# Two recurrent attention layers: filler products taken out behind the opening, last steps in halves, VectorE operations joined, a new order

**Profile.** One profiled execution on the slowest core, in us unless ns is written; L12 is line 12 of the kernel. 1 busy time (PEld: TensorE's weight loads), 2 busy tenths in 40 slices (PEclk: granted clock), 3 DMA queues, 4 the chain that ended last, 5 costly groups with the idle time before them and its releaser, 6 DMA issues.

```text
span 309.5 us, 6810 instructions; the slowest of 8 cores (306.8 to 309.5 us)
## 1 busy us (share of the span) xinstructions
PE 278.6 (90%) x2533; PEld 178.6 (58%) x2533; DVE 193.0 (62%) x719; ACT 151.8 (49%) x320; POOL 98.1 (32%) x144
## 2 busy tenths in 40 slices
PE   7799999999999889999999999998897799797993
...
DVE  3797698682027995684972536669359927881063
ACT  1332755547453224338347375614755274739910
POOL 6200572858683006528504885002000000000000
PEclk9957999999999999999999999999599659869998
...
GB/s 180 303 202 69 0 3 1 3 3 3 0 2 0 1 3 2 1 2 0 244 32 4 1 3 1 2 1 2 3 259 15 1 0 3 4 2 3 2 2 70
DMA packets 7026, 11.09 MB, mean 36 GB/s; under 512 B 720, under 2 KB 3792, under 8 KB 6992
## 3 DMA queue, kind: packets, MB, share of 16 engines
...
## 4 chain that ended last, share of the span: by engine, by line
PE 67%; ACT 11%; DVE 9%; issue 5%; POOL 3%; DMA 2%; SPq 1%; DVEq 0%; POOLq 0%; ACTq 0%; PEldq 0%
PE bank L1146 13%; PE bank L1202 8%; PE bank L1308 5%; PE bank L1258 4%; ACT probs L644 4%; PE bank L1099 4%; DVE bank L845 4%; PE bank L1114 3%; ACT probs L631 3%; PE bank L1220 3%; POOL key_sum L494 2%; PE bank L1044 2%; PE bank L1277 2%; PE bank L1016 2%; PE bank L1186 2%
## 5 line engine op out<-in xcount | busy, mean ns | idle before, releaser
L845 DVE CUSTOM_DVE_ANT_0 bank<-bank,res 128x128 f32<-128x128 f32 (+3 forms) x256 | 117.4, 523 | 43.1 <-PE bank L1114 31.6
L631 ACT ACTIVATE probs<-bank 128x384 f32<-128x384 f32 (+1 forms) x96 | 43.9, 532 | 23.9 <-PE bank L1146 23.0
L644 ACT ACTIVATE probs<-bank 128x384 f32<-128x384 f32 (+1 forms) x96 | 42.7, 558 | 8.1 <-PE bank L1164 7.9
L480 POOL TENSOR_SCALAR_AFFINE_SELECT probs<-probs 128x256 f32<-128x256 f32 x64 | 24.4, 408 | 46.6 <-ACT probs L631 46.6
L1202 PE MATMUL bank<-probs,v 128*64 128x512 f32 (+3 forms) x256 | 38.1, 439 | 0.2 <-ACT probs L631 0.2
L542 ACT ACTIVATE o<-bank 128x512 f32<-128x512 f32 x24 | 14.6, 606 | 40.9 <-PE bank L1202 28.8
L494 POOL TENSOR_TENSOR key_sum<-key_sum,probs 128x512 f32<-128x512 f32 (+1 forms) x32 | 32.3, 1009 | 2.5
L494 POOL TENSOR_TENSOR key_sum<-probs 128x768 f32<-128x768 f32 x16 | 29.3, 1830 | 1.7
L1202 PEld LDWEIGHTS bank<-probs,v 128*64 128x64 f32 x256 | 16.3, 136 | 19.2 <-issue 17.7
L845 DVE DVE_READ_ACCUMULATOR2_ANT rowmax<- 128x1 f32 x192 | 26.8, 140 | 0.0
L1146 PE MATMUL bank<-q_lead,k_lead 64*128 64x256 f32 (+2 forms) x128 | 25.4, 356 | 1.5 <-ACT probs L631 0.9
...
## 6 DMA issues: line engine op xcount, KB each, us to landing
...
```

What stands on the lines that cost most here:

```text
L480: last = nc.gpsimd.affine_select(pr[:, j], pr[:, j], [[0, 2], [1, P]], ALU.is_ge, 0.0, base=0, channel_multiplier=-1)
L631: nc.scalar.activation(probs0[:, room(i, 2 * p + c), a:b], ps[:, 0:b - a], ACT.Exp, scale=float(D0) ** -0.5).then_inc(drained(name), 1)
L644: nc.scalar.activation(probs1[i][:, j, a:b], ps[:, 0:b - a], ACT.Exp, scale=float(D1) ** -0.5).then_inc(drained(name), 1)
L845: last = v.tensor_tensor_reduce(ps[:, at:at + w], ps[:, at:at + w], R("maskq")[:, T - w:T], 1.0, -3e38, ALU.add, ALU.max, (rowmax0, rowmax ...
```

**Old kernel.**

| what | before |
|---|---|
| time, median of 3 | 311.11 us (310.95 to 311.45) |
| the profiled execution's own time | 311.22 us |
| its span on the slowest core | 309.5 us (cores: 306.8 to 309.5) |
| mean granted TensorE clock of the cores | 0.931 to 0.945 of full speed |
| TensorE busy | 278.6 us, 90% |
| VectorE busy | 193.0 us, 62% |
| ScalarE busy | 151.8 us, 49% |
| GpSimd busy | 98.1 us, 32% |

**Task.**

```python
def reference(...):
    x = L0_attn_x                                   # (16, 512, 128)
    xn = _layernorm(x, axis=-1)
    s = _L0_attn_ref(xn, Wq, Wkv, null_kv, Wout)    # 16 heads of 64, one shared key/value head, a null key, causal
    g = _silu(_L0_ffn_ref(xn, w_gate, w_up, w_down))  # gated, 128 -> 384 -> 128
    x = x + s * g
    xn = _layernorm(x, axis=-1)
    s = _L1_attn_ref(xn, W_qkv, b_qkv, W_proj, b_proj)  # 16 heads of 8, causal
    g = _silu(_L1_ffn_ref(xn, Win, bin_, W1, b1, W2, b2, Wout, bout))  # 64 small nets of 16 units
    x = x + s * g
    return x

def _L1_attn_ref(x, W_qkv, b_qkv, W_proj, b_proj):
    ...
    att = jnp.einsum('bhqd,bhkd->bhqk', q, k) * scale
    att = jnp.where(causal, att, -jnp.inf)
    att = jax.nn.softmax(att, axis=-1)
    out = jnp.einsum('bhqk,bhkd->bhqd', att, v)
    return out.transpose(0, 2, 1, 3).reshape(B, T, C) @ W_proj + b_proj
```

**Modification.** The 20 filler products behind the opening go (`warm.2.60`, `warm.8.69`, `warm.2.59`, `warm.4.65`, `warm.4.63`); in the opening 6 become 8 and stand behind the first transposes. `ORDER` has another order of steps and other banks almost throughout. `att` and `proj` are split into halves of two token blocks, each with its own store, and the bias product of `proj` no longer waits for `att`. VectorE's four small additions or multiplications in `lt`, `v1` and `tr` become one each. The clearing of `q_tops` moves from GpSimd to ScalarE, and GpSimd's other constants move ahead of the first rstd. Some transfers are written with flat patterns.

```diff
 ORDER = steps("""
-    ln.0@0 heat.3.1@0:3 heat.12.0@0:5 warm.6.67@0:2 nx.0@0 cut.0@0 xt.0@0:7 cut.4@0 prep0.0@0:1 kv@0:7 prep0.1@0:2
-    sm.0.0.0@0:70 sm.0.0.1@0:43 sm.0.1.0@0:61 qn@0:5 sm.0.1.1@0:57 cut.1@0 prep0.2@0:4 sm.0.0.2@0:31 sm.0.1.2@0:02
...
-    st.1.1.1@0:7430 nx.1@1 xt.1@1:4 st.1.1.2@0:6507 warm.2.60@0:1 mt.1.2@0:2 prep1.0@1:46 av1.1.0@0:0 sm.1.3.0@0:4317
-    av1.1.1@0 ffo@0:2 st.1.2.0@0:1637 s1@1:2 st.1.2.1@0:0541 v1@1:6 ex.0@1:0 sm.1.0.0@1:7216 warm.8.69@0:4
...
-    tr.0@0:5 tr.1@0:1 tr.2@0:3 av1.3.0@1:6 av1.3.1@1 tr.3@0:5 tr.0@1:3 tr.1@1:5 tr.2@1:4 att@0:7 tr.3@1:0 proj@0:6
-    att@1:4 warm.4.63@0:2 proj@1:2
+    heat.3.1@0:3 ln.0@0 cut.0@0 nx.0@0 heat.12.0@0:2 xt.0@0:1 cut.4@0 warm.8.73@0:4 prep0.0@0:1 kv@0:2 prep0.1@0:3
+    sm.0.0.0@0:62 sm.0.1.0@0:03 qn@0:4 sm.0.1.1@0:20 sm.0.0.1@0:41 sm.0.0.2@0:35 cut.1@0 prep0.2@0:2 vs@0:0
...
+    st.1.1.1@0:5012 nx.1@1 xt.1@1:4 st.1.1.2@0:6573 mt.1.2@0:1 prep1.0@1:25 s1@1:3 av1.1.0@0:2 ex.0@1:5
+    sm.1.3.0@0:4107 av1.1.1@0 st.1.2.0@0:4563 ffo@0:2 v1@1:7 st.1.2.1@0:6053 sm.1.0.0@1:4756 ex.1@1:4 sm.1.0.1@1:3051
...
+    av1.3.0@0:4 st.1.3.1@1:2567 av1.3.1@0 st.1.3.2@1:5320 tr.0@0:7 tr.1@0:5 tr.2@0:3 av1.3.0@1:2 av1.3.1@1 tr.3@0:7
+    att.0@0:3 tr.0@1:4 tr.1@1:3 att.1@0:6 proj.0@0:5 tr.2@1:3 tr.3@1:7 att.0@1:2 proj.1@0:6 proj.0@1:0 att.1@1:2
+    proj.1@1:5
 """)
...
-            pool.wait_ge(setup_g, 4)
-            nc.gpsimd.memset(q_tops[:].bitcast(F32), 0.0).then_inc(tops_cleared, 1)
...
             nc.scalar.activation(gated0[:, 0:NB], half_neg[:], ACT.Exp)
+            act.wait_ge(idle_made, 1)
+            zeros = wgu_rest[:].rearrange("p a c n -> p (a c n)").bitcast(F32)
+            blank = q_tops[:].rearrange("p r t -> p (r t)")
+            for at in range(0, RING * T, 2 * HID):
+                wide = min(2 * HID, RING * T - at)
+                last = copy(blank[:, at:at + wide], zeros[:, 0:wide])
+            last.then_inc(tops_cleared, 1)
...
                 elif kind == "att":
-                    for name in flow.distinct(i, stp, ("ffo",)):
-                        act.wait_ge(drained(name), after(i, name))
+                    half = slice(2 * P * stp[1], 2 * P * stp[1] + 2 * P)
...
-                    copy(att_t[i], ps[:]).then_inc(drained(stp), 1)
+                    copy(att_t[i][:, half], bank(stp)[:, half]).then_inc(drained(stp), 1)
...
                     a = att[i][:, n].rearrange("p (g j) d -> p g j d", g=NG)
-                    for g in range(NG):
-                        last = v.tensor_tensor(a[:, g], ps[:, g, :, 0:D1],
-                                               rec1[:, n, GH * g:GH * g + GH].unsqueeze(2).broadcast_to([P, GH, D1]), ALU.mult)
-                    last.then_inc(drained(stp), 1)
+                    v.tensor_tensor(a, ps[:, :, :, 0:D1], rec1[:, n, :].rearrange("p (g j) -> p g j", g=NG).unsqueeze(3).broadcast_to([P, NG, GH, D1]),
+                                    ALU.mult).then_inc(drained(stp), 1)
                 elif kind == "proj":
...
-                    v.scalar_tensor_tensor(ps[:], f1[i], 0.5, ps[:], ALU.mult, ALU.mult).then_inc(dve_chain[1], 1)
+                    half = slice(2 * P * stp[1], 2 * P * stp[1] + 2 * P)
+                    own = x[i][:].rearrange("p n d -> p (n d)")[:, half]
+                    v.scalar_tensor_tensor(ps[:, half], f1[i][:, half], 0.5, ps[:, half], ALU.mult, ALU.mult).then_inc(dve_chain[1], 1)
                     dve.wait_ge(dve_chain[1], next(chained[1]))
...
+                    v.tensor_tensor(own, own, ps[:, half], ALU.add).then_inc(drained(stp), 1)
...
                 elif kind == "proj":
-                    for name in flow.distinct(i, stp, ("att",)):
+                    pe.wait_ge(drained(stp), nth(i, stp))
+                    ps = bank(stp)
+                    blocks = (2 * stp[1], 2 * stp[1] + 1)
+                    mm(ps[:, P * blocks[0]:P * blocks[0] + 2 * P].rearrange("p (n d) -> p n d", n=2), ones_two[:],
+                       bp_two[:].unsqueeze(1).broadcast_to([P, 2, P]), start=True, stop=False, skip_group_check=True)
+                    for name in flow.distinct(i, stp, ("att", stp[1])):
                         pe.wait_ge(drained(name), after(i, name))
...
-                    for n in range(NB):
+                    for n in blocks:
                         last = mm(ps[:, P * n:P * n + P], att_t[i][:, P * n:P * n + P], R("wp"), start=False, stop=True,
                                   skip_group_check=True)
```

More of the change, by code:

```diff
@@ L113 @@
 ORDER = steps("""
-    ln.0@0 heat.3.1@0:3 heat.12.0@0:5 warm.6.67@0:2 nx.0@0 cut.0@0 xt.0@0:7 cut.4@0 prep0.0@0:1 kv@0:7 prep0.1@0:2
-    sm.0.0.0@0:70 sm.0.0.1@0:43 sm.0.1.0@0:61 qn@0:5 sm.0.1.1@0:57 cut.1@0 prep0.2@0:4 sm.0.0.2@0:31 sm.0.1.2@0:02
-    vs@0:5 max.0.0@0 prep0.3@0:7 gate.0@0:6 sm.0.2.0@0:25 mt.0.0@0:3 null@0:0 sm.0.3.0@0:34 up.0@0:7 st.0.0.0@0:65
-    st.0.0.1@0:04 sm.0.2.1@0:63 st.0.0.2@0:10 sm.0.3.1@0:46 st.0.1.0@0:75 st.0.1.1@0:30 sm.0.2.2@0:57 av0.0.0@0:6
-    cut.3@0 gate.1@0:7 sm.0.3.2@0:54 prep0.4@0:2 st.0.1.2@0:03 av0.0.1@0 max.0.1@0 ln.0@1 sm.0.4.0@0:41 mt.0.1@0:2
@@ L149 @@
-    sm.1.3.0@1:0435 mt.1.2@1:6 mt.1.3@0:7 ffo@1:1 sm.1.3.1@1:0732 av1.1.0@1:4 st.1.3.0@0:6105 av1.1.1@1
-    sm.1.3.2@1:7326 st.1.2.0@1:1705 st.1.2.1@1:2346 warm.4.65@0:1 st.1.2.2@1:7120 mt.1.3@1:4 st.1.3.1@0:5371
-    av1.2.0@1:0 st.1.3.2@0:3452 av1.2.1@1 st.1.3.0@1:3647 av1.3.0@0:5 st.1.3.1@1:3206 av1.3.1@0 st.1.3.2@1:2347
-    tr.0@0:5 tr.1@0:1 tr.2@0:3 av1.3.0@1:6 av1.3.1@1 tr.3@0:5 tr.0@1:3 tr.1@1:5 tr.2@1:4 att@0:7 tr.3@1:0 proj@0:6
-    att@1:4 warm.4.63@0:2 proj@1:2
+    heat.3.1@0:3 ln.0@0 cut.0@0 nx.0@0 heat.12.0@0:2 xt.0@0:1 cut.4@0 warm.8.73@0:4 prep0.0@0:1 kv@0:2 prep0.1@0:3
@@ new lines @@
+    sm.0.0.0@0:62 sm.0.1.0@0:03 qn@0:4 sm.0.1.1@0:20 sm.0.0.1@0:41 sm.0.0.2@0:35 cut.1@0 prep0.2@0:2 vs@0:0
+    sm.0.1.2@0:61 max.0.0@0 prep0.3@0:7 gate.0@0:3 sm.0.2.0@0:54 mt.0.0@0:0 up.0@0:2 null@0:6 sm.0.2.1@0:02
+    st.0.0.0@0:31 st.0.0.1@0:06 sm.0.2.2@0:53 sm.0.3.0@0:24 st.0.0.2@0:10 sm.0.3.1@0:67 st.0.1.0@0:53 sm.0.3.2@0:16
+    st.0.1.1@0:40 prep0.4@0:2 max.0.1@0 gate.1@0:7 st.0.1.2@0:04 up.1@0:2 sm.0.4.0@0:36 ln.0@1 mt.0.1@0:4 av0.0.0@0:5
+    sm.0.4.1@0:30 gate.2@0:7 av0.0.1@0 cut.3@0 av0.1.0@0:4 sm.0.4.2@0:06 prep0.5@0:1 av0.1.1@0 st.0.2.0@0:35
@@ new lines @@
+    st.0.2.1@0:62 den.0@0:4 sm.0.5.0@0:02 nx.0@1 st.0.3.0@0:67 st.0.2.2@0:03 sm.0.5.1@0:27 sm.0.5.2@0:26 max.0.2@0
+    prep0.6@0:0 st.0.3.1@0:75 st.0.3.2@0:16 sm.0.6.0@0:53 mt.0.2@0:2 prep0.7@0:7 av0.2.0@0:6 av0.2.1@0 sm.0.7.0@0:05
+    st.0.4.0@0:17 st.0.4.1@0:26 sm.0.6.1@0:35 sm.0.7.1@0:72 xt.0@1:0 av0.3.0@0:3 sm.0.6.2@0:75 sm.0.7.2@0:61 av0.3.1@0
+    max.0.3@0 den.1@0 st.0.4.2@0:32 st.0.5.0@0:61 prep0.0@1:0 mt.0.3@0:2 av0.4.0@0:3 st.0.5.1@0:72 st.0.5.2@0:50
+    av0.4.1@0 up.2@0:2 prep0.1@1:5 st.0.6.0@0:10 st.0.6.1@0:76 av0.5.0@0:3 av0.5.1@0 den.2@0 st.0.6.2@0:27
@@ new lines @@
+    st.0.7.0@0:35 st.0.7.1@0:60 st.0.7.2@0:27 av0.6.0@0:1 kv@1:5 prep0.2@1:7 down@0:6 av0.7.0@0:3 sm.0.0.0@1:57
+    av0.6.1@0 sm.0.1.0@1:50 av0.7.1@0 sm.0.0.1@1:76 den.3@0 sm.0.0.2@1:57 denc@0 lt@0:1 prep0.3@1:2 gate.0@1:0 rt@0:1
+    vs@1:7 sm.0.1.1@1:20 norm.0@0:3 sm.0.1.2@1:76 max.0.0@1 norm.1@0:1 norm.2@0:2 up.0@1:4 mt.0.0@1:5 sm.0.2.0@1:67
+    gate.1@1:5 out0.0@0:0 sm.0.2.1@1:26 norm.3@0:1 norm.4@0:3 out0.1@0 sm.0.3.0@1:67 st.0.0.0@1:52 sm.0.2.2@1:14
+    out0.2@0 out0.3@0 norm.5@0:2 st.0.1.0@1:14 st.0.0.1@1:25 st.0.0.2@1:73 sm.0.3.1@1:64 out0.4@0 norm.6@0:1 out0.5@0
@@ new lines @@
+    norm.7@0:5 prep0.4@1:2 st.0.1.1@1:46 st.0.1.2@1:15 sm.0.3.2@1:74 max.0.1@1 out0.6@0 sm.0.4.0@1:54 prep0.5@1:6
+    mt.0.1@1:1 up.1@1:7 sm.0.4.1@1:14 out0.7@0 av0.0.0@1:3 ln.1@0 av0.1.0@1:4 av0.0.1@1 sm.0.5.0@1:75 st.0.2.0@1:06
+    av0.1.1@1 sm.0.5.1@1:53 nx.1@0 st.0.2.1@1:70 den.0@1:4 sm.0.4.2@1:12 st.0.2.2@1:56 st.0.3.0@1:70 prep0.6@1:5
+    xt.1@0:1 gate.2@1:6 st.0.3.1@1:20 st.0.3.2@1:57 sm.0.5.2@1:13 up.2@1:1 max.0.2@1 prep1.0@0:50 prep0.7@1:1 s1@0:3
+    mt.0.2@1:5 av0.2.0@1:7 sm.0.6.0@1:10 sm.0.6.1@1:25 av0.2.1@1 av0.3.0@1:1 sm.0.6.2@1:02 av0.3.1@1 ex.0@0:3
@@ new lines @@
+    sm.0.7.0@1:65 sm.0.7.1@1:20 den.1@1 ex.1@0:7 st.0.4.0@1:53 sm.0.7.2@1:17 ex.2@0:0 ex.3@0:6 max.0.3@1 v1@0:5
+    mt.0.3@1:2 st.0.4.1@1:71 sm.1.0.0@0:0625 st.0.5.0@1:73 st.0.4.2@1:01 st.0.5.1@1:67 st.0.5.2@1:02 sm.1.0.1@0:3657
+    av0.4.0@1:1 st.0.6.0@1:23 st.0.6.1@1:56 av0.4.1@1 sm.1.0.2@0:0751 av0.5.0@1:2 st.0.6.2@1:65 av0.5.1@1 mt.1.0@0:1
+    sm.1.1.0@0:0536 den.2@1 st.0.7.0@1:07 st.0.7.1@1:52 st.0.7.2@1:10 av0.6.0@1:7 st.1.0.0@0:6210 av0.6.1@1 con.0@0:6
+    av0.7.0@1:2 sm.1.1.1@0:7610 av0.7.1@1 den.3@1 denc@1 sm.1.1.2@0:1765 ex.4@0:3 lt@1:1 st.1.0.1@0:3764 down@1:2
@@ new lines @@
+    rt@1:0 st.1.0.2@0:4173 norm.0@1:5 norm.1@1:1 ex.5@0:0 norm.2@1:5 norm.3@1:2 out0.0@1:0 norm.4@1:7 norm.5@1:3
+    out0.1@1 sm.1.2.0@0:2514 out0.2@1 mt.1.1@0:6 norm.6@1:2 ex.6@0:3 out0.3@1 out0.4@1 norm.7@1:3 ex.7@0:7 out0.5@1
```

(83 more changed lines are left out.)

5 lines of the change are left out of this document (2 added, 3 removed).

**Estimate beforehand.** TensorE was taken to bound most of the span (90% busy); 1.9 + 1.2 + 0.6 + 0.3 = 4.0 us less took 311.1 to about 307.1 us, set at 307.4 us with the unpriced order, range 303.0 to 311.3 us.

**Outcome.** New time over old: 1.0221, so slower.

| what | before | after |
|---|---|---|
| time, median of 4 runs | 311.28 us | 317.71 us (317.41 to 320.83) |
| ratio after to before, 95% interval | | 1.0221 (1.0194 to 1.0249) |
| the profiled execution's own time | 311.22 us | 317.89 us |
| its span on the slowest core | 309.5 us | 316.2 us (cores: 311.6 to 316.2) |
| mean granted TensorE clock of the cores | 0.931 to 0.945 | 0.914 to 0.928 |

The change makes the kernel 6.4 us slower. TensorE is busy 2.5 us longer although 20 products are gone.

What follows compares the result with a forecast made beforehand.

Steps and rivals of the forecast that it cites:

- a small gain or loss: Whole kernel: the new order moves waits everywhere, no row prices it; taken as small, within the range, likeliest time 307.4 us.
- half of their 3.77 us on the chain: Three filler groups on the chain of waits between 219 and 259 us: removing them gives back half, 1.9 us.
- The tail in halves: Last projection and VectorE's two passes before the store: about half of 2.43 us, or 1.2 us, goes.
- what stands around them: Tail: transpose, copy, bias product and last filler group shrink or leave the path, 0.6 us less some fixed cost.
- The opening: Start of the kernel: the moved clearing and the earlier first transposes are worth about 0.3 us.
- The way to the other side: Without fillers a half-clock stretch grows some 8 us, costing about 4 us; with poorer order 312.5 us; slower chance 0.14.
- gains of 4.0 us: Whole kernel: the sum 1.9 + 1.2 + 0.6 + 0.3 us, from 311.1 to about 307.1 us.

**Why the prediction was wrong.**

The forecast was 307.4 us (303.0 to 311.3), faster with a chance of 0.79; measured were 317.71 us, 6.4 us slower. The main cause is the new order of steps and banks. With the fillers kept, it takes the kernel from a ratio of 0.9926 to before (the new code in the old order) to 1.0143 (interval 1.0100 to 1.0186), about 6.8 us. Some 4 us of that arise in the first two thirds: with the new order there alone, and the fillers kept, the kernel takes 315.22 us, against 311.28 us with the old order under the same code. The second cause is that the filler products were taken out. In the new order that costs 0.8%, about 2.4 us; in the old order it costs 3.4 us under the new code (314.64 against 311.28 us) and about 4 us in the kernel before (315.45 us, ratio 1.0124). All the rest of the change won back 0.7%, about 2.3 us.

- **The new order was taken as a small gain or loss, since no row priced it.** This is the step that failed most: a term put at nothing measured about 6.8 us. Up to the transposes that open layer 1 of batch 1 both orders do the same steps, and the new one arrives there 4.2 us later with the fillers kept. Half clock is no part of that: it lasts 10.2 us up to there in either order. The products with the values cover 40.2 instead of 38.1 us and the layer-0 scores 24.1 instead of 21.5 us, at nearly equal length of one product; counted up to the start of the next product they take 1.3 and 1.5 us more, TensorE idles 1.1 us more, and two more filler products in the opening take 0.6 us. The new order breaks the former into 26 runs instead of 16. At one score step of batch 0 TensorE waits 1.01 us for VectorE, because two steps in a row were given the same bank. The Trainium skill, page "TensorE: Matmul & The Clock Gate", Part 3, says that products in different tiles of the array run concurrently. The trace agrees: five score products of 64 rows took 0.57 us together, two of them starting 4 ns apart, where one alone lasts 0.28 us or more. How the 4 us divide between breaks, bank waits and other neighbours was not tried one by one. Behind those transposes the new order loses another 2.6 us with the fillers kept (77.0 against 74.4 us up to the first division of the attention output). There TensorE waits 1.4 to 2.4 us on every core for the rows of batch 1's queries, and not at all in the old order; moving that transfer was not tried.
- **The fillers were expected to give back half of their 3.77 us on the chain, 1.9 us.** This step failed too, and its sign is wrong. The fillers' own time was read rightly; that VectorE was nearly full while one group ran was read from a window that holds only the last 0.3 us of the group. But they were paying for something else. With nothing but them taken out, the slowest core runs the stretch from 285 to 295 us at a granted clock of 0.69 instead of 1.00 and that from 240 to 270 us at 0.66 instead of 0.75, and the median core spends 51.6 instead of 39 us at half clock. By these figures the 12 us more cost at most about 6 us of full-speed work (an estimate); measured was a loss of 4 us. In the new order the fillers bring the median core from 53 back to 41 us at half clock, but only 0.8% of the time back. No run changed the clock by other means, so that they act through it alone is argued from these pairs. The Trainium skill, page "TensorE: Matmul & The Clock Gate", Part 1, says that the throttled state is the default and activity releases it, and under "A second HAM failure mode" that frequent small idle gaps between groups of products make the clock swing. The trace agrees: before, TensorE was busy 2.64 of the 4 us from 236 us on at full clock, and from 244 to 248 us it ran at 0.50.
- **The tail in halves was expected to give 1.2 us from the projection and VectorE's passes, and 0.6 us from what stands around them.** The mechanism was right, and the term was a little small. With all new code, the old order, the fillers kept and free banks for the tail, the kernel takes 308.78 us against 311.47 us of before, 2.7 us less (2.3 us by the ratio 0.9926). In the changed kernel the tail is 2.5 us shorter (14.1 against 16.6 us). The joined operations are in that number: VectorE's last division takes one operation of 0.29 us instead of four that end after 0.48 us.
- **The opening was expected to give 0.3 us.** It gave nothing in the new order. VectorE now waits for and splits the first weights ahead of the normalisation, which starts at 8.1 instead of 6.9 us on the median core; the first subtraction for the keys starts at 14.4 instead of 14.2 us. In the old order with the new code it starts at 13.9 us, but the transposes of layer 1 of batch 1 then start no earlier than before (218.1 against 218.2 us).
- **The way to the other side was named as the clock, with 312.5 us and a chance of 0.14.** The mechanism was the right one; its price of about 4 us was about right by itself in the old order (3.4 to 4 us). The end was missed because it was set against gains of 4.0 us, nearly half of them the fillers' supposed gain, and a costly order was not added in earnest.

By the ratios the parts are 2.3 us won by the new code in the old order, 6.8 us lost by the new order with the fillers, and 2.4 us lost by taking the fillers out of it: 6.9 us in all, which is the ratio of 1.0221. The intervals of these ratios are 0.9 to 1.3 us to either side, and the fillers' price depends on the order that they stand in.
